# Edge types loaded ahead of the basis, and 20,000 edges in 157 chunks of 128

## The edit

The types' load is issued by SP behind the destinations and sources and ahead of the first basis half, in place of ACT's queue. SP now waits for the iota row and all three edge lists before it issues the basis, and ACT waits for the types before it issues the loads of `x`, `ident` and `temperatures`. The edge lists are padded on the host with -1 to 157 x 128, which matches no node. The tiles of the edges have 128 partitions in place of 125; the rounds and the places of the mixes are set for 157 chunks.

```diff
 PADDED = 626
 HALF = PADDED // 2
 EDGES = 20000
-CHUNKS = EDGES // P
+CHUNKS = -(-EDGES // 128)
 D = 512
 K = D // 128
 D2 = 2 * D
...
     LAYERS = 2
     RADIX_BITS = 12
     RADIX = 1 << RADIX_BITS
-    ROUND_SIZES = (30, 30, 30, 30, 28, 12)
+    ROUND_SIZES = (31, 31, 31, 31, 21, 12)
     ROUND_ENDS = tuple(itertools.accumulate(ROUND_SIZES))
     ROUNDS = len(ROUND_SIZES)
     WHOLE = ROUNDS - 2
     LAST = ROUND_ENDS[-2]
     SLOTS = 13
     LEAD = 10
-    assert ROUND_ENDS[-1] == CHUNKS and max(ROUND_SIZES) * P < RADIX and max(ROUND_SIZES) * P * RADIX + EDGES < 1 << 24
+    assert ROUND_ENDS[-1] == CHUNKS and max(ROUND_SIZES) * 128 < RADIX and max(ROUND_SIZES) * 128 * RADIX + EDGES < 1 << 24
     assert ROUND_SIZES[-1] <= SLOTS
     MIX_BANK = COUNT_BANKS
     HALVES = 2 * LAYERS * STEPS
-    MIX_AFTER = (13, 18, 29, 29) + (35, 40, 45, 50, 54, 59, 59) + (65, 70, 75, 80, 84, 89, 89) + \
-                (95, 100, 105, 110, 114, 119, 119) + (125, 130, 135, 147, 147)
+    MIX_AFTER = (13, 18, 30, 30) + (36, 41, 46, 51, 56, 61, 61) + (67, 72, 77, 82, 87, 92, 92) + \
+                (98, 103, 108, 113, 118, 123, 123) + (129, 134, 139, 144, 144)
     TURN_AFTER = (21, 22, 23, 24, 25)
     ROWS_AT = (12, 14, 16, 18, 20)
     EXTREMES_AT = (44, 46, 48, 50, 52)
...
     def sb(name, shape, dt=F32):
         return nc.alloc_sbuf_tensor(name, shape, dt)
 
-    ids_i = sb("ids_i", [P, 3, CHUNKS], I32)
-    ids = sb("ids", [P, 3, CHUNKS])
-    iota = sb("iota", [P, NODES], FP16)
-    hot_dst = sb("hot_dst", [P, SLOTS, NODES], BF16)
-    hot_src = sb("hot_src", [P, SLOTS, NODES], BF16)
+    ids_i = sb("ids_i", [128, 3, CHUNKS], I32)
+    ids = sb("ids", [128, 3, CHUNKS])
+    iota = sb("iota", [128, NODES], FP16)
+    hot_dst = sb("hot_dst", [128, SLOTS, NODES], BF16)
+    hot_src = sb("hot_src", [128, SLOTS, NODES], BF16)
     att = sb("att", [MIX, LAYERS, 2])
     quarter = sb("quarter", [MIX, ROWS4])
     ones = sb("ones4", [MIX, 4])
...
     with nc.Block() as block:
         @block.sync
         def _(sp):
-            sp.dma_start(ids_i[:, 1, :], t["dst"].rearrange("(p c) -> p c", p=P)).then_inc(S["dst_in"], 16)
-            sp.dma_start(ids_i[:, 0, :], t["src"].rearrange("(p c) -> p c", p=P)).then_inc(S["src_in"], 16)
+            sp.dma_start(ids_i[:, 1, :], t["dst"].rearrange("(p c) -> p c", p=128)).then_inc(S["dst_in"], 16)
+            sp.dma_start(ids_i[:, 0, :], t["src"].rearrange("(p c) -> p c", p=128)).then_inc(S["src_in"], 16)
+            sp.dma_start(ids_i[:, 2, :], t["edge_type_2"].rearrange("(p c) -> p c", p=128)).then_inc(S["type_in"], 16)
+
+            for name in ("iota_in", "dst_in", "src_in", "type_in"):
+                sp.wait_ge(S[name], 16)
             for h in range(HALVES):
                 layer, step, half = h // (2 * STEPS), h // 2 % STEPS, h % 2
                 if h >= 2:
...
                                ACT.Copy).then_inc(S["ct_out"], 1)
 
             act.dma_start(iota[:, :], t["iota"]).then_inc(S["iota_in"], 16)
-            act.dma_start(ids_i[:, 2, :], t["edge_type_2"].rearrange("(p c) -> p c", p=P)).then_inc(S["type_in"], 16)
             act.dma_start(quarter[:, :], t["quarter"]).then_inc(S["att_in"], 16)
             act.dma_start(att[:, :, :], t["atts"]).then_inc(S["att_in"], 16)
+            act.wait_ge(S["type_in"], 16)
             act.dma_start(b.X[:, :, :], t["x"].rearrange("(m p) f -> p m f", p=P)).then_inc(S["x_in"], 16)
             act.dma_start(b.ident[:, :], t["ident"]).then_inc(S["ident_in"], 16)
             act.dma_start(b.temperatures[:, :], t["temperatures"]).then_inc(S["temperatures_in"], 16)
...
         "x", "src", "dst", "edge_type_2", "L0_gnn_cw", "L0_gnn_cb", "L0_ffn_W_exp", "L0_ffn_b_exp",
         "L1_gnn_ln_g", "L1_gnn_ln_b", "L1_ffn_experts", "L2_gnn_root1", "L2_gnn_bias1", "L2_gnn_root2", "L2_gnn_bias2", "L2_ffn_w2", "L2_ffn_beta",
         "L3_gnn_W1", "L3_gnn_W2", "L3_gnn_b2")}
+
+    for n in ("src", "dst", "edge_type_2"):
+        t[n] = np.pad(t[n], (0, 128 * CHUNKS - EDGES), constant_values=-1)
     for i in range(3):
         for n in ("mw1", "mb1", "mw2", "mb2") + (("lng", "lnb") if i else ()):
             t[f"L0_gnn_{n}_{i}"] = x[f"L0_gnn_{n}_{i}"]
...
         basis = basis.transpose(1, 4, 0, 2, 3, 5, 6).reshape(STEPS, 2, MIX, 8 * D)
         t[f"basis{i + 1}"] = np.pad(basis, ((0, 0), (0, 0), (0, 128 - MIX), (0, 0)))
     t["ident"] = np.eye(128, dtype=np.float32)
-    t["iota"] = np.tile(np.arange(NODES, dtype=np.float16), (P, 1))
+    t["iota"] = np.tile(np.arange(NODES, dtype=np.float16), (128, 1))
     t["quarter"] = np.tile(np.eye(ROWS4, dtype=np.float32), (BASES, 1))
     t["atts"] = np.stack([np.repeat(x[f"L2_gnn_att{i + 1}"].T, ROWS4, axis=0) for i in range(2)], axis=1)
     return t
```

## What the kernel has to compute

```python
E = 20000                                   # src, dst in 0..624, edge_type in 0..1
def rgcn_gate_layer(x, row, col, edge_type, basis, att, gate_w, root, bias):
    w = jnp.einsum('rb,bio->rio', att, basis)          # 30 x 512 x 512 -> 2 x 512 x 512
    x_j = x[col]
    ...
    msg = jnp.where((edge_type == 0)[:, None], msgs[0], msgs[1])
    agg = jax.ops.segment_sum(msg, row, num_segments=x.shape[0])
    return agg + x @ root + bias
```

## The kernel as it stood

| what | before |
|---|---|
| median of 3 runs | 1855.73 us (1853.88 to 1856.9) |
| the profiled execution's own time | 1859.47 us |
| its span | 1857.5 us |
| PE busy | 1683.4 us (91%) |
| DVE busy | 870.3 us (47%) |
| counting matmuls (L437), x1600 | 225.5 us busy |
| basis matmuls (L429), x512 | 62.8 us busy |
| mean granted clock of PE | 0.941 of full speed |

### One profiled run, no edit

The page is one execution under the profiler, slowest core; times in us unless marked ns, Lnnn a source line. Parts: engine busy times, 40 slices in busy tenths (PEclk is TensorE's granted clock), DMA queues, the critical chain, the costliest instruction groups (busy, mean ns, idle before and its releaser), DMA issues. The chain is left out here.

```text
span 1857.5 us, 21919 instructions
## 1 busy us (share of the span) xinstructions
PE 1683.4 (91%) x8782; PEld 1173.0 (63%) x8782; DVE 870.3 (47%) x1951; ACT 508.1 (27%) x878; POOL 323.2 (17%) x251
## 2 busy tenths in 40 slices
PE   5999997799999999998898789859999999998897
PEld 4766675644646546787765677548776465545784
DVE  6765568443456356643453345375641112376501
ACT  0220124441434323213362336232121111221320
POOL 0000000602304102322240224221200000222120
PEclk9999999899999998998999899959999989989899
DMA  4577675633003003403000200001203010202200
GB/s 146 215 272 275 263 272 203 183 149 119 23 1 115 0 1 92 141 1 108 1 1 1 91 1 2 0 23 52 91 17 125 0 58 0 86 0 97 81 11 28
DMA packets 44095, 155.34 MB, mean 84 GB/s; under 512 B 5826, under 2 KB 9210, under 8 KB 38636
## 3 DMA queue, kind: packets, MB, share of 16 engines
q1 hardware_dynamic: 42546, 152.35, 23.3%
q10 hardware_dynamic: 1448, 1.59, 0.2%
HBM read 141.86 MB, written 12.07 MB: 83 GB/s over the span
## 5 line engine op out<-in xcount | busy, mean ns | idle before, releaser
L437 PE MATMUL PS<-hot_src,hot_dst 125*125 125x447 bf16 (+4 forms) x1600 | 225.5, 301 | 19.0 <-DVE hot_src L268 19.0
L437 PEld LDWEIGHTS PS<-hot_src,hot_dst 125*125 125x125 bf16 x1600 | 185.4, 138 | 73.6 <-issue 20.6
L63 PE MATMUL PS<-part_w_high,part_x_high 128*128 128x512 f32 (+1 forms) x392 | 149.2, 381 | 4.3 <-DVE all_X L1368 2.3
L63 PE MATMUL PS<-part_w_low,part_x_high 128*128 128x512 f32 (+1 forms) x392 | 147.5, 376 | 0.0
L63 PE MATMUL PS<-part_w_high,part_x_low 128*128 128x512 f32 (+1 forms) x392 | 146.8, 374 | 0.0
L1449 POOL TENSOR_TENSOR part_w_low<-all_W,part_w_high 128x2048 fp32r<-128x2048 f32 x19 | 90.0, 4739 | 297.6 <-ACT part_w_high L1444 297.6
L63 PE MATMUL PS<-all_W,part_h_columns 128*125 128x512 f32 x240 | 108.2, 607 | 6.8 <-POOL part_h_columns L967 6.8
L848 POOL TENSOR_SCALAR part_hidden_columns<-all_XN 125x512 f32<-125x512 f32 x13 | 25.2, 1965 | 470.5 <-POOLq L2915 321.5
L63 PE MATMUL PS<-all_W,part_hidden_columns 128*125 128x512 f32 x240 | 105.0, 592 | 0.0
L266 DVE TENSOR_SCALAR hot_dst<-iota,ids 125x625 bf16<-125x625 f16 x160 | 61.0, 381 | 69.3 <-PE PS L437 69.2
L63 PEld LDWEIGHTS PS<-part_w_high,part_x_high 128*128 128x128 f32 x392 | 75.0, 191 | 19.3 <-issue 3.2
(11 more groups left out here) (408 smaller groups left out, 3098.7 us busy)
## 6 DMA issues: line engine op xcount, KB each, us to landing
all_W<-in_basis SPq DMA_DIRECT2D x32, 2048.0 KB, 8.2
all_W<-in_L_gnn_mw SPq DMA_DIRECT2D x6, 2048.0 KB, 12.1
all_W<-in_L_ffn_W_exp SPq DMA_DIRECT2D x8, 1024.0 KB, 5.6
all_W<-in_L_ffn_experts SPq DMA_DIRECT2D x8, 1024.0 KB, 5.7
all_W<-in_lora_fc SPq DMA_DIRECT2D x8, 1024.0 KB, 9.7
mixed_dram<-all_W SPq DMA_DIRECT2D x2, 2048.0 KB, 15.8
all_W<-mixed_dram SPq DMA_DIRECT2D x2, 2048.0 KB, 8.9
late<-in_L_gnn_cw SPq DMA_DIRECT2D x3, 1024.0 KB, 5.2
```

Source lines behind the costliest of these rows:

```text
L63: last = pe.matmul(out, lhsT, rhs, start=(n == 0), stop=(n == len(pairs) - 1))
L437: return pe.matmul(PS[0:P, bank, at:at + end - first], hot_dst[:, slot, m * P:(m + 1) * P], hot_src[:, slot, first:end], start=(c == first ...
```

## On the chip

About level: a run takes 0.48% less time than it did.

| what | before | after |
|---|---|---|
| median (8 runs each) | 1856.32 us (1853.12 to 1857.62) | 1846.26 us (1842.67 to 1850.62) |
| the profiled execution's own time | 1859.47 us | 1843.58 us |
| its span | 1857.5 us | 1841.8 us |
| PE busy | 1683.4 us | 1673.1 us |
| counting matmuls | x1600, 225.5 us | x1570, 221.0 us |

The changed kernel is 10.1 us faster. The ratio is 0.9952, with a 95% interval of 0.9938 to 0.9966. The two profiles' spans are 15.7 us apart, more than the medians: the profiled execution of before (1859.47 us) lies above all eight of its timed runs, and that of after (1843.58 us) near the low end of its own. Of these 15.7 us, 12.3 lie in the counting part, which is the subject here.

A forecast was written before the change was run, and what follows sets the result against it. The prediction took TensorE to set the pace of the counting part once begun, with everything behind waiting for the counts. 1855.7 less 11 us (earlier start) and 4.2 us (three fewer chunks) gave 1840.5, taken as 1841 us, range 1833 to 1850.

The forecast's parts named there:

- The step that said why the types were late: Kernel start: VectorE idle 10.55 us because the types' small load shares the DMA engines with 4 MB of basis.
- The first term, the start: Start of counting: types land near 7 to 8 us, first matmul at about 8 us in place of 19, saving 11 us.
- The step that failed: Load of `x` at the start: it leaves later, but VectorE's 13-chunk lead hides a wait of a few microseconds.
- the forecast sum: Whole kernel: 1855.7 less 11 for the start and 4.2 for the chunks, 1840.5 us.
- The second term, the chunks: Counting part: a fuller chunk costs the same 1.39 us, so three fewer save 4.2 us.
- The rival, the basis landing at 9.4 us: Basis loads while counting: some thirty halves each wait 0.6 us, 18 us in all, about 1859 us; slower overall 0.03.
- The 8.8 us of the sum: Room for a basis landing: five chunks and a mix, 6.93 + 1.92 us, against a landing of 8.2 us.

## Afterwards

### Why the prediction was right in its direction and range, and where it missed

The prediction was 1841 us (1833 to 1850), and the changed kernel took 1846.26: inside the range, faster as forecast, but 10.1 us faster where 15.2 was the sum. It stayed inside because the range ended 9.5 us above the sum; the cost that was met, a wait for the load of `x`, had been put at nothing.

**The main cause.** The kernel is 10.1 us faster because the counting stands 5.0 us further at its second mix and because 3 of 160 chunks are gone, about 5 us by the traces. The counting starts 12.9 us earlier, as VectorE reads the edge types at 4.77 us in place of 17.63, but a wait for `x` takes most of that back. Either half of the change makes the start early: the edge lists in 128 rows, or the types issued ahead of the basis and the basis held back. With the new chunks and the old order of loads the kernel took 1844.04 us (ratio to before 0.9935, 0.9915 to 0.9954) and began counting at 5.58 us; with the new order and the old chunks it took 1855.11 us (0.9993, 0.9982 to 1.0004). So the reshaping to 157 x 128 brings the whole measured gain, and the new order adds none to it. With the new chunks, the old order and the four small loads (destinations, sources, types, iota) each issued as 125 and 3 rows, the count began only at 15.71 us, and the kernel still took 1846.95 us (0.9956, 0.9941 to 0.9971). It has its second mix at 44.76 us, the changed kernel at 44.67: with `x` as late as there, a start 9.6 us earlier was worth nothing more.

**The step that said why the types were late.** It read VectorE's idle 10.55 us as the types' small load sharing the DMA engines with 4 MB of basis, cured by issuing it earlier and nothing large beside it. That is half of it. The cure works (with the new order and chunks of 125 the types were used at 6.58 us), but the sharing hurt only while the small loads had 125 rows. With the basis issued at 1.68 us and 128 rows everywhere, the types were used at 4.23 us; with iota, types, destinations and sources issued as 125 + 3 rows, at 14.35 us, in the same order and the same chunks (the basis issued at 2.21 us). The Trainium skill, "DMA: Bandwidth & Descriptors" (Why a DMA increments its semaphore by 16 and not by 1), says that a DMA uses the largest number of engines up to 16 that divides the outermost size of both its sides: by that, 5 for 125 rows, 16 for 128 or 112. An estimate by that rule is 5/16 = 0.31 of the engines busy for a load of 125 rows alone; this case's traces agree, with 0.35 and 134 GB/s while `x` was nearly alone, and 0.34 and 129 GB/s with the basis held back until `x` is there, where with the basis under way the kernel before has 1.00 and 410 GB/s (8 to 14 us).

**The first term, the start: 11 us.** The start itself was under-sized (12.9 us), but what was left of it at the second mix was 5.0 us. The step that failed is the one that put the later `x` at nothing: it leaves later, but VectorE's lead of 13 chunks over TensorE hides a wait of a few microseconds. The lead was worth until about 25.7 us; `x` was used at 30.04 us. TensorE stood for 6.16 us, and its granted clock then fell to the lower level, which cost 2.8 us more (ten matmuls in 2.87 us in place of 1.39, a mix in 3.23 in place of 1.92). The first 130 matmuls went about 1.0 us faster than in the kernel before, and 12.9 - 6.2 - 2.8 + 1.0 gives the 5.0 (to rounding). Only the landing of the basis was checked against its deadline, and not that of `x`, though the load's 1.25 MB in 125 rows had left the DMA engines only a third busy from 16 to 26 us in the kernel before (0.34 and 128 GB/s). Two runs give the price. With the load of `x` issued as 112 and 13 rows and nothing else changed the kernel took 1837.08 us, 9.2 us less than the changed kernel (ratios to before of 0.9908 and 0.9952, intervals apart); with the basis held until `x` had landed, 1839.46 us, 6.8 us less (ratio 0.9914). Both take the wait away, and the time comes to the forecast sum, 1840.5, or a little under it (by the ratios, 1839.2 and 1840.4 beside 1856.32). That is not the sum come true: their second mix is 13.6 and 13.7 us earlier than before, more than the 11 of the term. Without the change's new waits for the edge lists the kernel took 1841.71 us: they were not needed for the types, and they delay `x` (used at 26.87 us without them); that this is worth time is likely but not shown, as the ratios' intervals overlap.

**The second term, the chunks: 4.2 us.** It held. From the second mix to the start of the counts' last transpose the two kernels with 160 chunks took 268.1 and 268.0 us, and the eight with 157 took 260.8 to 264.7 us, 262.9 on average, which is 5.2 us less. Most of the spread is the wait for the basis at the change of layer and what the lower clock adds behind it and at the last mix but one. Without these the two take 261.3 and 261.1 us and the eight 257.1 to 257.9, which is 3.2 to 4.2 us less. The estimate that a chunk of 128 rows costs no more than one of 125 is borne out: fifty matmuls take 6.93 us before and after.

**The rival, the basis landing at 9.4 us instead of 8.2 and each of some thirty halves waiting 0.6 us.** It did not happen. The median landing was 8.2 us before and after, and TensorE's waits for the basis while it counts went from 4.23 to 3.48 us in all. Its price of 18 us was also too high: a half's load is issued when the half two before it is mixed, and where mixes stand five chunks apart that leaves 6.93 + 1.92 + 6.93 = 15.8 us. The 8.8 us of the sum are the room only where two mixes stand together, at five places.

**What stays open.** The traces differ by more than the medians (15.7 against 10.1 us in span). The profiled execution of before was above all its timed runs, with 2.6 us at the lower clock behind one wait of 4.23 us, so part of the 12.3 us by which the counting part became shorter there is chance, as is part of the 3.4 us behind it. How the gain of 10.1 us splits to a microsecond can't be told from single traces. That all four small loads in 125 + 3 rows delay the types far more than two of them was shown; why was not. Each split load is also one more DMA, and the destinations and sources were never split alone. For `x`, a split into two parts of other sizes was not tried, so that the gain comes from the 112 rows and not from the splitting rests on the engines' busy share (0.98 in place of 0.35 towards the end of the load).

### What to carry to other kernels

Look at the row count of every load on the path at the start: a load of 125 rows moved at about 130 GB/s with the DMA engines a third busy, and splitting it into 112 and 13 rows was worth 8 to 9 us here. When one load is put ahead, check the deadline of each one that is put behind it, by what the profile shows of its own speed, and not only that of the largest. A wait taken out of the start of TensorE's work costs more where it comes back in the middle, since the clock may fall behind it: here 6.16 us of wait brought 2.8 us at the lower clock. So before a start is made earlier, ask which load it runs into next.

### What the runs showed of the hardware that was not expected

- How soon small loads issued a microsecond ahead of a large one are there depends on their rows. In one and the same order, the types (78 KB) were used at 4.23 us with 128 rows in all four small loads and at 14.35 us with 125 + 3 in all four, while 4 MB of basis came behind.
- Splitting a transfer by rows made it faster: `x` as 112 + 13 rows was used at 23.74 us, as 125 rows at 30.04 us, beside the same basis.
- Whether the clock falls behind a wait is not settled by the wait's length in these traces. At the change of layer, behind 3.15 us of idle, the mix stayed at 1.92 us in the changed kernel; behind 3.11 us it took 2.73 us in another. At the last mix but one TensorE idles 2.57 or 2.58 us in every kernel: in five of the ten traces the mix behind it took 1.92 or 1.93 us, in the other five 3.01 to 3.49 us. The changed kernel and the one with its chunks and the old order of loads, at that mix:

```profile
287.38 1.92 PE L433 MATMUL PS<-all_W,mixer 120*32 120x512 f32 x16 [2.58 <-issue]
285.00:290.00 5.00, 2.62 (x26) 1.26 (x27) 5.00 (x13) 1.64 (x4) 0.00 (x0) 1.00 0.64 272
```

```profile
284.05 3.49 PE L429 MATMUL PS<-all_W,mixer 120*32 120x512 f32 x16 [2.58 <-issue]
285.00:290.00 5.00, 5.00 (x37) 2.40 (x30) 3.47 (x9) 1.64 (x3) 0.00 (x0) 0.77 0.02 7
```

The mean granted clock from 285 to 290 us is 1.00 in the one and 0.77 in the other (third figure from the end of the second lines). Single traces of such kernels thus differ by 1.4 to 1.6 us at this place and by up to 2.7 us at the change of layer.
